# Router work placed between attention products, and three jobs handed to other engines, in a cross-attention and top-2 expert kernel

### What is the reference?

```python
x = x + attention(layernorm(x), ctx)            # softmax over 77 keys, 16 heads of 64
xf = layernorm(x)
probs = softmax(xf @ Wg + bg)
top_v, top_i = top_k(probs, 2)
top_v = top_v / (top_v.sum(-1) + 1e-6)
for e in range(8):                              # D_FF = 512
    h = silu(xf @ W1[e] + b1[e]) * (xf @ W3[e] + b3[e])
    out = out + combine[..., e] * (h @ W2[e] + b2[e])
x = x + out
```

### What was edited?

- PE: `logits(0)` stands in the middle of the products of tile 4, `count_ranks(0)` in those of tile 5, `x2T` of tiles 4 and 5 after the first transposes of tile 6, `logits(1)` before those of tile 7, `count_ranks(2)` inside `up(1)`, the second dispatch's `slot_rows` before `down(1)`. ACT's evacuations follow that order.
- DVE: one-hots pair by pair (`tensor_scalar` with a 32-bit `q_of`) for one `tensor_tensor` with a broadcast operand; the second dispatch (`other_bases` to `one_hots(2)`) in one run ahead of `gated(1)`; `first_one_hots` and `load_expert(0)` ahead of `idx`.
- The attention outputs of tiles 6 and 7 go PSUM to `y_out` on ACT, and are added to `x` on POOL; before, DVE did it.
- The expert numbers of slots 5 to 22 are worked out on POOL, behind `last_powers`.
- `x2` of tiles 4 to 7 is added at the end by DVE while it reads PSUM; before, by 4 identity products on PE with an ACT copy.

```diff
@@ gpsimd
+            def add_last(t):
+                pool.wait_ge(y_copied, t - FIRST + 1)
+                pool.wait_ge(x2_ok, t)
+                pool.tensor_tensor(x2[:, t, :], x_sb[:, t, :], y_out[:, t, :], ALU.add).then_inc(x2_ok, 1)
+            def other_experts():
+                pool.wait_ge(base_ok, 1)
+                pool.tensor_tensor(end_e[:, :], base[0:1, :], padded[0:1, :], ALU.add).then_inc(eid_p, 1)
...
+                for k in range(3):
+                    some = E >> (k + 1)
+                    pool.tensor_tensor(ended[:, 0:some, :], ended[:, 0:some, :], ended[:, some:2 * some, :], ALU.add).then_inc(eid_p, 1)
+                    pool.wait_ge(eid_p, 5 + k)
+                pool.tensor_scalar(eid[:, FULL:NT], ended[:, 0, :], float(E - 1), None, ALU.min).then_inc(eid_ok, 1)
...
                 if j == FULL:
                     last_powers()
+                    other_experts()
                 gather(j)
@@ scalar
+            empty_x2T(0)
             empty_pT(TB + 1)
-            empty_x2T(0)
             empty_y(TB)
             normed(0)
-            empty_pT(TB + 2)
-            empty_x2T(1)
+            empty_pT(TB + 2, 1, lambda: empty_x2T(1))
...
+            for t in groups[2]:
+                act.wait_ge(*((y_own, t - T + 4) if t in Y_OWN else (st_mm, slot[("y", t)] + 1)))
+                act.activation(y_out[:, t, :], y_bank(t), ACT.Copy).then_inc(y_copied, 1)
...
-            act.wait_ge(own_mm, 2)
-            act.activation(xn[:, TB:T, :], OWN_AT[1].rearrange("p (t d) -> p t d", d=P), ACT.Copy).then_inc(o_ok_2, 1)
@@ vector
-                ins = dve.tensor_tensor(perm[:, pairs, :], iota_q[:, :].rearrange("p (o q) -> p o q", o=1).broadcast_to([P, len(g) * K, P]),
-                                        q_of[:, g.start:g.stop, :].rearrange("p t (k o) -> p (t k) o", o=1).broadcast_to([P, len(g) * K, P]),
-                                        ALU.is_equal)
+                for t in groups[n]:
+                    for k in range(K):
+                        ins = dve.tensor_scalar(perm[:, t * K + k, :], iota_q[:, :], q_of[:, t, k:k + 1], None, ALU.is_equal)
+                ins.then_inc(perm_ok, 1)
...
             late_stats(4)
-            add_direct(5)
             ranks(0)
             blocks_of(0)
-            one_hots(0, range(0, TB // 2))
+            add_direct(5)
+            one_hots(0)
             shifts(1)
             top_two(1)
-            one_hots(0, range(TB // 2, TB))
...
             first_tiles()
+            first_one_hots()
+            load_expert(0)
             dve.wait_ge(idx_1_mm, 1)
             dve.tensor_scalar(idx[:, 0:FULL], FIRST_AT, row_base[:, 0:1], None, ALU.add).then_inc(idx_1_ok, 1)
-            first_one_hots()
-            add_direct(6)
-            add_direct(7)
+            late_stats(6)
+            late_stats(7)
             taken_blocks()
-            load_expert(0)
...
             gated(0)
-            other_bases()
-            other_experts()
             load_expert(1)
             load_expert(2)
+            other_bases()
             ranks(2)
             blocks_of(2)
+            other_tiles()
+            one_hots(2)
+            gated(1)
             dve.wait_ge(ld["bias"], 16)
             bias_down(0)
-            gated(1)
-            other_tiles()
-            one_hots(2)
             other_rows()
             gated(2)
+            load_expert(3)
+            load_expert(4)
...
+            dve.wait_ge(own_mm, 2)
+            dve.tensor_tensor(xn[:, TB:T, :], x2[:, TB:T, :], OWN_AT[1].rearrange("p (t d) -> p t d", d=P), ALU.add).then_inc(o_ok_2, 1)
@@ tensor
-            attend(TB, open_y(TB), range(CH))
+            bank = open_y(TB)
+            attend(TB, bank, range(CH // 2))
             logits(0)
-            attend(TB + 1, open_y(TB + 1), range(CH))
+            attend(TB, bank, range(CH // 2, CH))
+            bank = open_y(TB + 1)
+            attend(TB + 1, bank, range(CH // 2 + 1))
+            count_ranks(0)
+            attend(TB + 1, bank, range(CH // 2 + 1, CH))
+            prob_T(TB + 2, 0)
+            tokens_x2T(1)
+            for i in range(1, len(pt_groups)):
+                prob_T(TB + 2, i)
+            logits(1)
             for i in range(len(pt_groups)):
-                prob_T(TB + 2, i)
-            count_ranks(0)
-            tokens_x2T(1)
-            for i in range(len(pt_groups) - 1):
                 prob_T(TB + 3, i)
-            logits(1)
-            prob_T(TB + 3, len(pt_groups) - 1)
...
-            count_ranks(2)
-            up(1)
+            up(1, lambda: count_ranks(2))
...
+            slot_rows(T * K, tile_hit, OTHER_AT, hit_ok, idx_mm)
             down(1)
             up(3)
             load_expert(4)
-            slot_rows(T * K, tile_hit, OTHER_AT, hit_ok, idx_mm)
...
-            for t in range(TB, T):
-                pe.matmul(own_at(t), ident[:, :], x2[:, t, :], start=(t == TB), stop=False, skip_group_check=True)
```

More of the change, by code:

```diff
@@ L148, in build @@
         floor_i = sb("floor_i", [P, T, K], I32)
-        q_of = sb("q_of", [P, T, K], F16)
+        q_of = sb("q_of", [P, T, K])
         val = sb("val", [P, T, K])
@@ L181, in build @@
         out_row = sb("out_row", [P, NT], U32)
-        ended = sb("ended", [1, NT - FULL, E])
+        ended = sb("ended", [1, E, NT - FULL])
         end_e = sb("end_e", [1, E])
@@ L256, in build @@
         perm_ok = sem("perm_ok")
+        y_copied = sem("y_copied")
+        base_ok = sem("base_ok")
+        eid_p = sem("eid_p")
         hit_ok = sem("hit_ok")
@@ L571, in last_powers @@
                                    shifted[:, FIRST:T, :].rearrange("p t e -> p (t e)"), ALU.pow).then_inc(expo_2_ok, 1)
+            def add_last(t):
[5 more added lines that the diff above has]
+                pool.tensor_tensor(end_e[:, :], base[0:1, :], padded[0:1, :], ALU.add).then_inc(eid_p, 1)
+                pool.wait_ge(eid_p, 1)
+                pool.tensor_tensor(end_e[:, :], end_e[:, :], taken_e[0:1, :], ALU.add).then_inc(eid_p, 1)
+                pool.wait_ge(eid_p, 2)
+                pool.tensor_tensor(ended[:, :, :], iota_j[0:1, FULL:NT].rearrange("p (o j) -> p o j", o=1).broadcast_to([1, E, NT - FULL]),
+                                   end_e[:, :].rearrange("p (e o) -> p e o", o=1).broadcast_to([1, E, NT - FULL]),
+                                   ALU.subtract).then_inc(eid_p, 1)
+                pool.wait_ge(eid_p, 3)
+                pool.tensor_scalar(ended[:, :, :], ended[:, :, :], 0.0, None, ALU.is_ge).then_inc(eid_p, 1)
+                pool.wait_ge(eid_p, 4)
+                for k in range(3):
[3 more added lines that the diff above has]
+                pool.tensor_scalar(eid[:, FULL:NT], ended[:, 0, :], float(E - 1), None, ALU.min).then_inc(eid_ok, 1)
             shift_logits(range(0, FIRST), G - 1, shift_ok)
+            for t in groups[2]:
+                add_last(t)
             def gather(j):
@@ L701, in _, with empty_pT @@
                     empty_xnT(2, stage_bank(("xnT", 2))).then_inc(st_free, 1)
-            def empty_pT(t):
+            def empty_pT(t, ahead_of=None, first=None):
                 for i, g in enumerate(pt_groups):
+                    if i == ahead_of:
+                        first()
                     act.wait_ge(st_mm, slot[("pT", t, i)] + 1)
@@ L928, in blocks_of, with one_hots @@
                                        ALU.subtract))
[L930 to L934, removed]
-                ins = dve.tensor_tensor(perm[:, pairs, :], iota_q[:, :].rearrange("p (o q) -> p o q", o=1).broadcast_to([P, len(g) * K, P]),
-                                        q_of[:, g.start:g.stop, :].rearrange("p t (k o) -> p (t k) o", o=1).broadcast_to([P, len(g) * K, P]),
-                                        ALU.is_equal)
-                if last:
-                    ins.then_inc(perm_ok, 1)
+            def one_hots(n):
+                for t in groups[n]:
+                    for k in range(K):
+                        ins = dve.tensor_scalar(perm[:, t * K + k, :], iota_q[:, :], q_of[:, t, k:k + 1], None, ALU.is_equal)
+                ins.then_inc(perm_ok, 1)
             def over_pairs(ap, n):
@@ L1010, in other_bases @@
                 link(dve.tensor_tensor(low_pad[:, :, 0:E], lower[:, :, :], over_pairs(padded[:, :], E), ALU.mult))
-                link(dve.tensor_reduce(base[:, :], low_pad[:, :, :], AX.X, ALU.add))
+                dve.tensor_reduce(base[:, :], low_pad[:, :, :], AX.X, ALU.add).then_inc(base_ok, 1)
+                dve.wait_ge(base_ok, 1)
             def other_tiles():
@@ L1026, in other_tiles @@
                                   ALU.mult).then_inc(hit_ok, 1)
[L1028 to L1035, removed]
             def other_rows():
@@ L1433, in own_rows @@
                 for t in range(T):
-                    ins = pe.matmul(own_at(t), back_to[:, n, t * P:(t + 1) * P], y_sb[:, j % YR, :], start=(n == 0 and t == 0),
```

(1 more changed line is left out.)

### What did one profiled run look like?

How to read it: one execution, slowest core, us unless ns; L and a number is a source line. 1 busy time by engine, 2 the same in 40 slices (tenths; PEclk the granted TensorE clock), 3 DMA queues, 4 the chain that set the end, 5 groups by cost and what they waited for, 6 DMA issues and landing times.

```text
span 152.9 us, 4062 instructions
## 1 busy us (share of the span) xinstructions
PE 141.0 (92%) x1208; PEld 134.0 (88%) x1208; DVE 101.7 (66%) x313; ACT 77.3 (51%) x209; POOL 86.2 (56%) x106
## 2 busy tenths in 40 slices
PE   5998978889999999987988989999999999999991
PEld 5997857779998999986887889999999999999991
DVE  0529789969999996888686877347454364485441
ACT  3178483787464594940255223453675644634131
POOL 3542934395845787211785077777777777776000
PEclk9999999999999999999999999999999999999998
DMA  4999996140000002127967518987779776811343
GB/s 132 333 325 290 271 151 97 31 134 8 0 0 6 2 0 95 47 69 201 291 201 234 182 34 202 336 265 221 209 151 365 256 265 194 273 57 56 101 190 137
DMA packets 20013, 24.50 MB, mean 160 GB/s; under 512 B 3085, under 2 KB 11625, under 8 KB 19993
## 3 DMA queue, kind: packets, MB, share of 16 engines
q1 hardware_dynamic: 17952, 20.57, 47.3%
q0 software_dynamic: 1440, 2.82, 5.9%
q10 hardware_dynamic: 601, 0.87, 1.6%
HBM read 19.91 MB, written 4.33 MB: 159 GB/s over the span
## 4 chain that ended last, share of the span: by engine, by line
PE 76%; DVE 12%; ACT 5%; issue 2%; DMA 2%; DVEq 1%
PE psum L1407 23%; PE psum L1420 13%; PE psum L1469 9%; PE psum L1451 6%; PE psum L1176 3%; PE psum L1178 3%; PE psum L1177 3%; PE psum L1434 2%; DMA ctx_sb<-in_ctx_dram 2%; PE psum L1193 2%; ACT g_room L655 2%; PE psum L1210 1%; PE psum L1246 1%; DVE perm L935 1%; PE psum L1392 1%
## 5 line engine op out<-in xcount | busy, mean ns | idle before, releaser
L1407 PE MATMUL psum<-probT,w 128*128 128x128 f32 x368 | 45.2, 276 | 0.3 <-ACT probT L741 0.3
L1407 PEld LDWEIGHTS psum<-probT,w 128*128 128x128 f32 x368 | 43.0, 192 | 0.5 <-ACT probT L741 0.5
L752 ACT ACTIVATE prob<-psum,bias_col 128x128 f32<-128x128 f32 x92 | 26.3, 368 | 33.4 <-PE psum L1407 32.3
L1110 DVE SCALAR_TENSOR_TENSOR probT<-psum,bias_col,prob 128x128 f32<-128x128 f32 x92 | 26.1, 345 | 23.2 <-ACT prob L752 22.8
L585 POOL DMA_INDIRECT g_room<-xf_scratch,idx x22 | 22.1, 1003 | 17.6 <-DVE idx L1040 5.9
L1420 PE MATMUL psum<-w,probT 128*128 x184 | 24.6, 277 | 1.6 <-DVE probT L1110 1.6
L547 POOL TENSOR_TENSOR prob<-prob,rowsum 128x1232 f32<-128x1232 f32 x8 | 18.0, 2250 | 11.7 <-DVE rowsum L848 11.7
L1420 PEld LDWEIGHTS psum<-w,probT 128*128 128x128 f32 x184 | 22.4, 191 | 2.0 <-issue 2.0
L594 POOL DMA_INDIRECT y_scratch<-xnT,out_row x16 | 16.3, 1018 | 5.5 <-issue 4.0
L1469 PE MATMUL psum<-vo,probT 128*128 128x128 f32 (+1 forms) x160 | 19.3, 276 | 0.0
L1469 PEld LDWEIGHTS psum<-vo,probT 128*128 128x128 f32 (+1 forms) x160 | 18.5, 192 | 0.0
(11 more groups left out here) (181 smaller groups left out, 202.3 us busy)
## 6 DMA issues: line engine op xcount, KB each, us to landing
w<-in_L_ffn_W_dram SPq DMA_DIRECT2D x54, 256.0 KB, 5.4
early<-in_L_xattn_W_kv_dram SPq DMA_DIRECT2D x2, 512.0 KB, 5.9
y_scratch<-zero_rows SPq DMA_DIRECT2D x2, 512.0 KB, 8.7
x_sb<-in_x_dram SPq DMA_DIRECT2D x2, 256.0 KB, 4.8
early<-in_L_xattn_W_q_dram SPq DMA_DIRECT2D x1, 512.0 KB, 5.9
early<-in_L_xattn_W_out_dram SPq DMA_DIRECT2D x1, 512.0 KB, 8.3
early<-in_L_ffn_b_dram SPq DMA_DIRECT2D x1, 512.0 KB, 3.8
xf_scratch<-xf SPq DMA_DIRECT2D x2, 256.0 KB, 2.2
```

The costliest lines, as they stand in the source:

```text
L752: act.activation(silu[:, j % 2, c, :], psum[:, 2 * (j % 2), c * P:(c + 1) * P], ACT.Silu, bias=bias_col[:, 0, bass.ds(expert, 1), c]).then ...
L1110: dve.scalar_tensor_tensor(out=hT[:, j % 2, c, :], in0=psum[:, 2 * (j % 2) + 1, c * P:(c + 1) * P], scalar=bias_col[:, 1, bass.ds(expert[j ...
L1407: ins = pe.matmul(psum[:, 2 * (j % 2) + a, c * P:(c + 1) * P], w13[:, j % WR, a, c * P:(c + 1) * P], xt[:, j % XR, :], start=True, stop=True)
```

### What were the times without the change?

| what | value |
|---|---|
| median of 3 runs | 155.66 us (154.34 to 155.89) |
| the profiled execution | 154.62 us, its span 152.9 us |
| PE busy | 141.0 us (92%) |
| DVE / ACT / POOL busy | 101.7 / 77.3 / 86.2 us |
| granted PE clock, whole span | 0.997 |
| PE busy 60 to 70, 70 to 75, 75 to 80, 80 to 85, 85 to 90 us | 9.54, 3.74, 4.50, 4.25, 4.12 us |
| PE busy 90 to 100, 100 to 110, 110 to 140 us | 10.00, 10.00, 30.00 us |
| PE waits for DVE: L1420, L1360, L1373, L1384 | 1.6, 1.0, 0.6, 0.3 us |
| `y_back` loads, issue to landing | 3.3 / 4.0 / 4.6 us (least, median, most) |

### What did the forecast say?

PE never stops from 90 us, so gains must come from 62 to 90 us, set by DVE's router chain, or the last ten microseconds. 1.1 + 1.1 - 0.3 + 0.1 = 2.0 us off 155.66 gave 153.7 us, range 152.0 to 155.4.

### What happened to the run time?

Change in run time: +0.67%.

The changed kernel takes 156.57 us (median of 20 executions, 155.36 to 158.15), the kernel before 155.35 us (20 executions, 154.34 to 155.90). The ratio is 1.0067, with a 95% interval of 1.0045 to 1.0089, taken without the four slow executions of the changed kernel (157.9 us and more): slower by about 1.0 us, where 2.0 us less had been forecast.

The account below looks back on a forecast made before the run.

Parts of the forecast that it names:

- `sel` of group 1 comes earlier, about 0.6 us: First dispatch: group 1's logits no longer stand behind tile 7's transposes, so its `sel` comes about 0.6 us earlier.
- Four one-hots at 0.4 us, 0.3 us off the path: First dispatch: four 0.69 us operations become sixteen small ones; four of those at 0.4 us save 0.3 us.
- The one-hots of slot 0 start before `idx`, with warm-ups limiting: First dispatch: these one-hots (0.95 us) precede `idx`; direct product starts about 1.1 us earlier, warm-ups keep it from gaining all.
- 1.1 us in the second dispatch: Expert numbers leave DVE, dispatch runs in one piece before `gated(1)`, `down(2)` loses its 0.88 us wait: about 1.1 us gained.
- 0.3 us lost by late expert numbers: Second dispatch: numbers come some 3.5 us later, after the power; slot 5's weights may land just as needed: 0.3 us lost.
- the strongest way to a slower kernel: Late numbers on POOL hold slots 5 and 6's weights, PE stands 3 to 4 us: 157.5 us; slower by over 1%: 0.11.
- The end: Last ten microseconds: dropping 0.89 us of identity products gains only 0.1 us, as `y_back` loads and the last add hold it.

### Why the prediction missed

The main cause of the slower kernel is one DVE operation that ran into a POOL operation. By moving the router steps of the first four tiles into the attention products, the change brought `sel`, the DVE's add of two masks in SBUF that PE needs to count the ranks, under POOL's 2.25 us normalization of the last tile, which also reads SBUF. `sel` took 2.14 us instead of 0.20 us, and PE waited 1.82 us for it. With `sel` alone written so that it reads one SBUF tensor, it took 0.22 us, and the kernel went from 156.60 us (ratio 1.006) to 154.92 us (ratio 0.9992). With the order of these steps alone put into the kernel before, `sel` took 2.14 us and the kernel 157.12 us against 155.09 us (ratio 1.0124), though part of that loss is the add of tile 5, which in that kernel stands ahead of the ranks and waits for PE too. And the operation that stood was the one with two SBUF inputs: `ranked`, a `tensor_tensor` of a mask in SBUF and a tensor in PSUM, took 0.22 us in the middle of the same POOL pass.

The Trainium skill, in "SBUF — State Buffer", section "SBUF: two separate sides", calls the port pair that VectorE shares with GpSimd "an exclusive lock, not a bandwidth split": when a GpSimd instruction that reads SBUF has started first, a VectorE operation with two SBUF inputs waits out the whole of it, and so does one in a mode that uses two ports. The traces agree on the first clause: `sel` (two SBUF inputs) ends 0.05 us after POOL. With `sel` repaired `floor_i`, a `tensor_scalar` of SBUF to SBUF, took 0.89 us for 0.17 us and ended 0.03 us after POOL, which fits the second clause; the trace does not tell in which mode it ran.

Point by point:

**"`sel` of group 1 comes earlier, about 0.6 us": this step failed.** It was worked out from PE's order, with DVE's operations at the durations of the trace before, and says nothing of what POOL would be doing at the new time. The row of POOL's 2.25 us pass from 58.29 to 60.54 us was in that trace, and the `sel` of group 0, moved 1.5 us ahead of its 60.66 us, falls inside it. So `sel` of group 1 came later and not earlier: counted from POOL's normalization of tile 6, it ended 1.3 us later than before in the profile of the changed kernel whose clock stayed up (11.56 against 10.22 us), and 2.2 us later in the one whose clock fell. Even with `sel` repaired the step brings nothing. The times from the start of POOL's normalization of tile 6 (55.24 us before, 56.38 us repaired, 55.00 us changed), read from the timelines:

| from there to | before | changed, sel repaired | changed |
|---|---|---|---|
| end of `sel`, group 0 | 5.62 | 4.40 | 6.30 |
| end of `sel`, group 1 | 10.22 | 10.36 | 12.40 |
| numbers of the first dispatch (`hit`) ready | 15.54 | 16.26 | 20.43 |
| direct product starts | 17.31 | 17.54 | 21.71 |
| `up(0)` starts | 19.45 | 19.42 | 23.58 |
| `up(4)` starts | 34.20 | 33.67 | 37.77 |

(The last column holds about 7 us at 1.2 GHz.) With `sel` repaired, group 0 is 1.2 us earlier, and group 1 gets none of it. First the add of tile 5 stands behind the ranks and the held `floor_i`, and PE waits 0.78 us for it. With that add moved back in front as well, PE had the logits of group 1 at 63.60 us, but DVE took them only at 64.78 us: all eight one-hots of group 0 (1.39 us) now stand before the top two of group 1, where the kernel before had four of them there (0.69 us) and the other four after `sel`, while PE counted. That kernel took 154.81 us (ratio 0.9982, interval 0.9951 to 1.0013), which can't be told from the kernel before. That the one-hots are what holds group 1 is read from this trace and was not tried.

**"Four one-hots at 0.4 us, 0.3 us off the path": mis-sized.** Four small ones take 0.74 us, one operation for four took 0.69 us. With `sel` repaired, two more DVE operations on this stretch met the two adds of tiles 6 and 7 that are now on POOL: `val` took 0.40 us and `start` 0.29 us for 0.17 us each. Both read two SBUF tensors, and they ended 0.02 and 0.03 us after the adds. From `sel` of group 1 to `hit` it is 5.90 us in place of 5.32 us.

**"The one-hots of slot 0 start before `idx`, with warm-ups limiting": the mechanism held.** From the numbers of the first dispatch to the direct product it took 1.28 us in place of 1.77 us, 0.5 us gained, and 0.3 us more up to `up(0)`. It pays back what the steps above lost, and no more: `up(0)` starts at 19.42 us with `sel` repaired, 19.45 us before.

**"1.1 us in the second dispatch": half of it.** The wait of `down(2)` went, as said, but `down(1)` came later: from `down(0)` to `down(1)` it is 4.78 us in place of 3.82 us, because everything from `other_bases` to `one_hots(2)` runs before `gated(1)`, and `slot_rows` waits 0.7 and 0.2 us ahead of it. From `up(0)` to `up(4)`, 14.75 us became 14.25 us.

**"0.3 us lost by late expert numbers", and, as the strongest way to a slower kernel, PE standing 3 to 4 us for the weights (157.5 us): it did not happen.** The numbers came 11.2 us after `up(0)` started, in place of 6.4 us, which is later than had been reckoned, and PE never waited for the weights of slots 5 and 6. The kernel did become slower, but by the late `sel`.

**The end, "0.1 us": the sign right, the size too low.** From the start of the last two `down` to the end it took 11.47 us before, 10.96 to 11.33 us in the kernels with the change, so 0.1 to 0.5 us less. The 0.89 us of identity products were worth a fraction: with `sel` repaired the chain that ended last goes through 3.95 us of a `y_back` load.

**Left out of the sum: 0.35 us that lie outside the span.** The time of an execution was 1.70 to 1.80 us over its span in all 41 executions with the old program or its reordered form whose span was taken, and 2.03 to 2.31 us in all 64 with the change or variants of it. Every kernel with the jobs on POOL and the new one-hots has it, the reordered one does not. Which part makes it was not tried. With `sel` repaired the traces give 1.0 us less inside the span, from POOL's normalization of tile 6 on; 0.35 us of it goes back this way. Where the rest goes is not shown. The start of the kernel varies enough to hide it: the same changed kernel reached that normalization at 55.00 us in one profile and at 56.40 us in another, with 16 of its warm-up transposes taking 2.24 us or 3.62 us.

**The clock is a second, smaller part.** In the profile of the changed kernel PE idled 1.82 us and the clock fell to 1.2 GHz from 63 us to about 70 us. Over all 30 executions of it the mean granted clock was below 0.993 in 14, against none of 37 of the kernel before and none of 20 with `sel` repaired. Of the 20 executions behind the result, the 9 with a mean clock of 0.997 or more have a median of 156.02 us, so the clock accounts for about 0.5 us of the 1.2 us between the medians; the other 0.7 us are there without it. In the kernel with 16 extra products in the wait, the clock fell behind another wait of PE, of 1.72 us. But that idling at the wait is what lets the clock fall was not shown: with 12 transposes in the wait, which left 0.5 us of it, the mean clock was still below 0.993 in 3 of 10, and with the order of the steps alone, where PE waits the same 1.82 us, in 1 of 4.

### What carries over to other kernels?

When a step is moved to an earlier time, look up what the other engine is doing at that time, not only what the step waited for: a DVE operation that reads two SBUF tensors, or a `tensor_scalar` from SBUF to SBUF, can stand for the whole length of a POOL operation. If such a short operation is on the critical path, write it so that it reads one SBUF tensor (a reduction over a strided view, or an operand in PSUM), or keep it clear of POOL's long passes. And before moving work ahead of a wait, ask whether it used to sit in the shadow of one: with eight one-hots ahead of the top two, logits that were ready waited about 1.2 us, where four ahead and four in the wait for PE had been the order before.

### What did the runs show of the hardware?

- A DVE add of 128x32 took 2.13 to 2.14 us in the five profiled executions in which POOL's 2.25 us pass had started 0.15 to 0.16 us before it; a reduction of the same data took 0.22 us there, also under POOL, and so did an operation of the same kind with one input in PSUM (`ranked`, 128x64).
- One `tensor_scalar` one-hot of 128x128 f16 costs about 0.17 to 0.19 us in a row of eight or four, as much per one-hot as one `tensor_tensor` over four (0.69 us).
- A DVE operation was also long under an indirect DMA issued by POOL: in the changed kernel `taken_r`, a `tensor_scalar` of 128x8, took 0.42 us for 0.17 us, from 77.79 to 78.21 us, while POOL's gather ran from 77.00 to 78.25 us. The two operations ahead of it under the same gather, `room_left` and `taken_e`, took the 0.14 and 0.17 us that they took before. What tells them apart was not tried.
- 16 products of f32 data appear as 32 matmuls and took 3.74 us.
- The time outside the span differs between programs, by 0.35 us here, and is the same from execution to execution within 0.3 us.
